# W1 and W3 by one level of Strassen's scheme over two halves of the tokens, W2 summed over pairs of row tiles, in a cross-attention and gated-FFN kernel

## The chip, the cores and the metric

The kernel runs on one core of a Trainium2 chip. Its time is the device time of that core in microseconds (us), the median of several executions. The engines are named as in the profile: PE is TensorE (PEld its weight loads), DVE VectorE, ACT ScalarE, POOL GpSimd, SP the queue that issues most DMAs. ACTq is ACT's instruction queue, which issues the transposing DMAs.

## What is computed

```
x = x + xattn(layernorm(x), ctx, ctx)       # x, ctx: (16, 128, 1024), 8 heads, weights 128x128
x = x + ffn(layernorm(x))                   # 2048 tokens of 1024

def ffn(x):                                 # hidden = 2752 = 21.5 x 128
    W1, W3 = dequant(w1, s1), dequant(w3, s3)   # 2752 x 1024, 4-bit, groups of 64
    W2 = dequant(w2, s2)                        # 1024 x 2752
    a = einsum('bsd,hd->bsh', x, W1)
    b = einsum('bsd,hd->bsh', x, W3)
    return einsum('bsh,dh->bsd', silu(a) * b, W2)
```

Each packed integer holds two signed 4-bit values, and `dequant` is a shift, a mask with sign and a product with the group's scale. The FFN's operands are split into an fp16 high part and an fp16 low part, and each product is three fp16 matmuls (high by high, high by low, low by high).

## The kernel before

**Attention.** Sixteen batches go through a software pipeline, one `att_step` each. PE runs, in this order, `scores` of batch b, `project_k` and `project_vq` of b+1, `wo_prob` of b, `attend` of b. DVE has the maxima, the statistics of two layernorms (`stats_1` of b+2, `stats_2` of b-1), the reciprocals (`invert`), the copies of k and q out of PSUM and the residual. ACT has eight exponentials, `copy_v`, `copy_wop`, the two normalisations and `x_high`, the fp16 high part of the FFN's input; POOL has `rstd_1`, `rstd_2`, `scale_prob` (the product with the reciprocals, which `wo_prob` waits for) and `x_low`. ACT then issues one transposing DMA of 2048 fp16 columns a batch (`turn_x`), and a plain DMA puts the result in its place in `xT`. ctx comes from DRAM one batch at a time, into two buffers. Once, `partition_all_reduce` on POOL finds the largest scale over all partitions; the weights are scaled by powers of two from it.

**FFN.** The hidden rows are tiles of 128, 21 whole ones and a last half one that holds rows of W1 and W3 together. For each tile three weight tiles (W1, W3, W2; 128x1024 each) are loaded, unpacked and scaled on DVE (`unpack`, `scale_weights`), split into high and low on POOL (`split`), and transposed by a DMA from ACT's queue (`weight_slot`). PE multiplies the tile with four groups of 512 tokens (`gate_up`: W1 and W3, 8 blocks of 128 along K, three matmuls each), and between these runs `down` of the previous tile: for each of 32 units (128 tokens by 512 outputs) three matmuls into a PSUM bank, which DVE adds into `acc` (`add_y`, 672 times). `acc` holds all 16 batches in SBUF. Every engine's program loops over pairs of tiles. Semaphores carry each wait; every engine works through its own list in order. A tile has 192 + 96 = 288 matmuls of 512 columns, the end tile 96 + 64, all 6208.

Of the kernel before, what the change touches and what calls it, by code (L numbers as in the profile page):

```python
# [5 lines left out]
def bass_xattn_ffn_kernel(nc, x, ctx_in, wq, bq, wk, bk, wv, bv, wo, bo, w1, s1, w2, s2, w3, s3, out):  # L6

# [8 lines left out]
    P = 128  # L16
# [21 lines left out]
    HSH = 13
    TINY = 2.0 ** -40
    WARM = 28  # L40

    with ExitStack() as stack:
# [20 lines left out]
        wT = sb("wT", [P, 4, P], fp32)  # L63
        bq_row = sb("bq_row", [P, P], fp32)
        bk_row = sb("bk_row", [P, P], fp32)
# [22 lines left out]
        gate_dve = sb("gate_dve", [P, 1], fp32)  # L88
        gate_pool = sb("gate_pool", [P, 1], fp32)
# [4 lines left out]
        def part(n, count, dt=fp32):  # L94
            view = shared[:, n * L:(n + count) * L]
            return view if dt is fp32 else view.bitcast(dt)

        ctx = [part(0, 1), part(1, 1)]
        vbuf = [part(2, 1), part(3, 1)]
        xn, qT, kT, prob, wop, x2 = (part(n, 1) for n in range(4, 10))  # L100

        x2_16 = xT[:, B - 1].rearrange("p h k s -> p (h k s)")
        turned = xT[:, B - 2].rearrange("p h k s -> p (h k s)")
        x2_16_last = part(1, 1, fp16)
        w_nat = part(9, 1)
        h_hi = [part(0, 1, fp16), part(1, 1, fp16)]
        h_lo = [part(2, 1, fp16), part(3, 1, fp16)]
        silu_sb = [part(4, 1)[:, 0:TW], part(4, 1)[:, TW:2 * TW]]  # L110
        h32 = [part(5, 1)[:, 0:TW], part(5, 1)[:, TW:2 * TW]]
        w13 = [w13_even[:, :], part(6, 2, fp16)]
        w2T = [part(8, 1, fp16), part(9, 1, fp16)]

        def w13_at(slot, which, half):
            o = (2 * which + half) * L
            return w13[slot][:, o:o + L]
# [936 lines left out]
```

## Time and profile before

| | |
|---|---|
| median of 3 runs | 1559.31 us (1559.2 to 1560.83) |
| span of the profiled execution | 1555.7 us, first to last instruction |
| the profiled execution against the runs | the runs' median is 3.6 us above the span: what lies around the span |
| busy: PE, DVE, ACT, POOL | 1532.7, 863.0, 258.7, 430.3 us |
| granted TensorE clock, mean | 0.996 |
| share of the DMA engines' time: the transposing queue, the other | 15.8%, 9.7% |

A matmul's record runs on after the next one has begun, so the cost of one is the distance between two starts, not the recorded duration. The rows further down carry the start, the duration and, in brackets, what the engine waited for.

### The profile page before, as it was taken

To read this page: it belongs to the slowest core of one execution; us is meant where nothing else is said; L and a number is where in the kernel's file an instruction comes from. 1 tells how busy PE (TensorE), PEld (TensorE's weight loads), DVE (VectorE), ACT (ScalarE), POOL (GpSimd) and SP (SyncE) were. 2 spreads that over 40 slices of the span, in tenths; PEclk is the share of its full clock that TensorE was granted. 3 is DMA by queue.
4 is the path that set the end of the run, shared out by engine and by line. 5 is a ranking of instruction groups with operands and counts; after the bars stand their busy time and mean duration, and the time that the engine had idled before them with its cause. 6 is when DMAs were issued, how large, how long until landed. Compare 5 with 4: busy or idle time off the path is not lost.

```text
span 1555.7 us, 21345 instructions
## 1 busy us (share of the span) xinstructions
PE 1532.7 (99%) x7598; PEld 765.6 (49%) x7598; DVE 863.0 (55%) x1358; ACT 258.7 (17%) x550; POOL 430.3 (28%) x407
## 2 busy tenths in 40 slices
PE   8799999999999999999999999999999999999998
PEld 7689954444444444444444444444444444444442
DVE  6698744555464555554645555545555555464435
ACT  5578730000010101010101010101010101010110
POOL 2465454222131222221312223222222131222200
PEclk9899999999999999999999999999999999999999
DMA  6466652212121212121212121212121121120114
GB/s 187 119 180 194 155 128 60 45 41 45 34 51 24 54 30 44 40 44 34 51 24 54 30 44 41 44 34 51 24 54 30 37 47 40 38 45 19 28 54 176
DMA packets 220733, 96.09 MB, mean 62 GB/s; under 512 B 190368, under 2 KB 212640, under 8 KB 220704
## 3 DMA queue, kind: packets, MB, share of 16 engines
q10 hardware_dynamic: 171072, 50.08, 15.8%
q1 hardware_dynamic: 49632, 45.63, 9.7%
q8 instruction: 17, 0.28, 0.1%
q14 instruction: 12, 0.10, 0.0%
HBM read 37.49 MB, written 8.39 MB: 29 GB/s over the span
## 4 chain that ended last, share of the span: by engine, by line
PE 95%; issue 2%; DVE 1%; DMA 1%; POOL 0%; ACT 0%; ACTq 0%; DVEq 0%; POOLq 0%
PE bank L660 19%; PE bank L661 19%; PE bank L662 19%; PE bank L692 10%; PE bank L693 9%; PE bank L694 9%; PE bank L633 2%; PE bank L645 1%; PE bank L611 1%; PE bank L598 1%; PE bank L622 1%; PE bank L607 1%; PE bank L699 1%; DMA shared<-in_L_xattn_Wo_dram 0%; PE bank L698 0%
## 5 line engine op out<-in xcount | busy, mean ns | idle before, releaser
L918 DVE SCALAR_TENSOR_TENSOR acc<-bank,y_scale,acc 128x512 f32<-128x512 f32 x672 | 499.0, 750 | 595.3 <-PE bank L694 572.0
L365 POOL TENSOR_TENSOR shared<-shared 128x512 f16<-128x512 f32 x84 | 120.8, 1439 | 895.4 <-ACT shared L521 895.4
L660 PE MATMUL bank<-xT,w_even 128*128 128x512 f16 x704 | 266.8, 379 | 1.0 <-DMA w_even<-w_nat 1.0
L662 PE MATMUL bank<-xT,w_even 128*128 128x512 f16 x704 | 266.8, 379 | 0.0
L661 PE MATMUL bank<-xT,w_even 128*128 128x512 f16 x704 | 266.8, 379 | 0.0
L692 PE MATMUL bank<-shared 128*128 128x512 f16 x672 | 255.2, 380 | 0.1
L660 PE MATMUL bank<-xT,shared 128*128 128x512 f16 x672 | 254.9, 379 | 0.0
L661 PE MATMUL bank<-xT,shared 128*128 128x512 f16 x672 | 254.7, 379 | 0.0
L662 PE MATMUL bank<-xT,shared 128*128 128x512 f16 x672 | 254.7, 379 | 0.0
L693 PE MATMUL bank<-shared 128*128 128x512 f16 x672 | 254.7, 379 | 0.0
L694 PE MATMUL bank<-shared 128*128 128x512 f16 x672 | 254.7, 379 | 0.0
L515 ACT ACTIVATE shared<-bank,a_scale 128x512 f32<-128x512 f32 x84 | 57.7, 687 | 1046.1 <-PE bank L662 1046.1
L358 POOL TENSOR_TENSOR w_nat<-q_int,w_nat 128x1024 f16<-128x1024 f32 x65 | 138.5, 2130 | 5.4
L900 DVE TENSOR_TENSOR q_int<-q_int,s_sb 128x1024 f32<-128x1024 int32 x65 | 118.1, 1818 | 7.8
L692 PEld LDWEIGHTS bank<-shared 128*128 128x128 f16 x672 | 65.6, 98 | 93.5 <-DVE acc L918 16.9
L660 PEld LDWEIGHTS bank<-xT,w_even 128*128 128x128 f16 x704 | 68.9, 98 | 84.1 <-issue 1.2
L662 PEld LDWEIGHTS bank<-xT,w_even 128*128 128x128 f16 x704 | 68.9, 98 | 83.1
L661 PEld LDWEIGHTS bank<-xT,w_even 128*128 128x128 f16 x704 | 68.9, 98 | 82.8
L660 PEld LDWEIGHTS bank<-xT,shared 128*128 128x128 f16 x672 | 65.7, 98 | 80.9 <-issue 3.4
L694 PEld LDWEIGHTS bank<-shared 128*128 128x128 f16 x672 | 65.7, 98 | 79.3
L662 PEld LDWEIGHTS bank<-xT,shared 128*128 128x128 f16 x672 | 65.7, 98 | 79.3
L661 PEld LDWEIGHTS bank<-xT,shared 128*128 128x128 f16 x672 | 65.8, 98 | 77.5
(79 smaller groups left out, 1153.4 us busy)
## 6 DMA issues: line engine op xcount, KB each, us to landing
raw<-in_L_ffn_w_dram SPq DMA_DIRECT2D x109, 128.0 KB, 2.2
acc<-in_x_dram SPq DMA_DIRECT2D x16, 512.0 KB, 4.4
shared<-in_ctx_dram SPq DMA_DIRECT2D x16, 512.0 KB, 3.7
out_dram<-acc SPq DMA_DIRECT2D x16, 512.0 KB, 2.6
xT<-xT ACTq DMA_DIRECT2D x14, 512.0 KB, 3.9
raw<-in_L_ffn_w_dram SPq DMA_DIRECT2D x21, 256.0 KB, 3.0
shared<-w_nat ACTq DMA_TRANSPOSE x43, 4.3
w_even<-w_nat ACTq DMA_TRANSPOSE x22, 4.3
```

Of the source, the lines that this page charges most:

```text
L358: nc.gpsimd.tensor_tensor(w_nat16[:, slot, 1, :], f, w_nat16[:, slot, 0, :], ALU.subtract).then_inc(s_wlo, 1)
L365: nc.gpsimd.tensor_tensor(h_lo[at[1]][:, o:o + TW], h32[t % 2], h_hi[at[1]][:, o:o + TW], ALU.subtract).then_inc(s_hlo, 1)
L515: nc.scalar.activation(silu_sb[t % 2], a_ps[t % 2][:, :], ACT.Silu, scale=a_scale[:, 0:1]).then_inc(s_silu, 1)
L633: mm = nc.tensor.matmul(wop_ps[hf][:, cols(h)], prob[:, cols(hf * HH + h)], wT[:, 3, :], start=True, stop=True)
L660: nc.tensor.matmul(dst, w_hi, x_hi, start=(k == 0), stop=False)
L661: nc.tensor.matmul(dst, w_hi, x_lo, start=False, stop=False)
L662: return nc.tensor.matmul(dst, w_lo, x_hi, start=False, stop=(k == K - 1))
L692: nc.tensor.matmul(dst, hi[:, tok], w2_at(at[1], 0, odd), start=True, stop=False)
L693: nc.tensor.matmul(dst, hi[:, tok], w2_at(at[1], 1, odd), start=False, stop=False)
L694: mm = nc.tensor.matmul(dst, lo[:, tok], w2_at(at[1], 0, odd), start=False, stop=not and_last)
L900: nc.vector.tensor_tensor(w, q, s, ALU.mult).then_inc(s_wf, 1)
L918: nc.vector.scalar_tensor_tensor(out=a, in0=y, scalar=y_scale[:, 0:1], in1=a, op0=ALU.mult, op1=ALU.add).then_inc(s_acc, 1)
```

## The change

**Tokens in two halves.** The 22 tiles of hidden rows are gone through twice, once for batches 0 to 7 and once for 8 to 15: 44 steps (`NS`). `acc` holds eight batches; the residual goes to DRAM (`x_res`) and comes back, and the second half's transposed input is kept in DRAM (`x_half`) until its turn.

**Strassen (Winograd's form).** In a step, the two weight tiles (W1, W3) by the two halves of K, times the two halves of K by two groups of 512 tokens, is a 2x2 by 2x2 block product. It is done in 7 block products of 4 x 3 matmuls, not 8: `p1, p6, p2, p5, p7, p3, p4`. For it the weights are combined on DVE (`combine_w`, four sums of 512 columns, before the split), the inputs on POOL (`combine_x`, once a pair of batches, in attention), and the products are summed on the way out of PSUM: `copy_p1` on ACT, `add_t2, add_t3, add_c22, add_c12, add_c21` on DVE. The high half of the input (`x_high_even`, `x_high_odd`: 1024 and 2560 columns a pair) moves from ACT to DVE; the low halves on POOL are 1024 and 2560 columns too; the transposes are 7168 columns a pair. The weights are prepared in parts x, y (1024 columns) and z (1536), high on ACT (`w_high`), low on POOL (`w_low`), and W2 likewise (`w2_high`, `w2_low`).

**W2 over pairs.** `down` adds two row tiles, six matmuls, in one PSUM bank of five; one `add_y` for them, 352 in all. In step n the units of pair n//2 - 1 run between the products, the first eight in an even step, the other eight in the odd step.

**The rest.** The program is written out without loops; the largest scale goes through DRAM (`s_top`) instead of `partition_all_reduce`; the small gate instructions of DVE and POOL are gone.

```diff
-            def gate_up(at, t, piece):
...
-                for k in range(2 * part_of, 2 * part_of + 2):
-                    mm = product(dst, w13_at(at[1], m, 0)[:, cols(k)], w13_at(at[1], m, 1)[:, cols(k)], t, k)
+            def product(n, m, dst, first):
+                wj, xj = OPERANDS[m]
+                if n == NT:
+                    pe.wait_ge(half_in[xj], 16)
+                for k in range(HH):
+                    mm = multiply(n, dst, wj, xj, k, first and k == 0, k == HH - 1, more=not first)
+                mm.then_inc(s_p[m], 1)
...
+            def ffn_step(n):
+                for s, form in enumerate((p1, p6, p2, p5, p7, p3, p4)):
+                    form(n)
+                    units(n, s, 2 if s == SLOTS - 1 else 1)
...
+            def turn_odd(p):
+                act.wait_ge(s_xlo_o, p + 1)
...
+                    act.wait_ge(half_out, 16 * (2 * (p - NP) + 1))
...
+                    if b == 15:
+                        keep_half(NP, False)
...
-            pool.wait_ge(s_smax, 5)
-            nc.gpsimd.partition_all_reduce(smax_all[:, :], smax[:, :], P, bass.bass_isa.ReduceOp.max).then_inc(s_smax_all, 1)
+                        sp.dma_start(s_top, smax[:, :]).then_inc(s_top_out, 16)
+                        sp.wait_ge(s_top_out, 16)
+                        sp.dma_start(top_row, s_top.rearrange("(a p) n -> a (p n)", a=1).to_broadcast([P, 3 * P])).then_inc(s_top_in, 16)
...
+            def x_high_odd(p):
+                dve.wait_ge(s_t, 3 * p + 3)
+                after(dve, turn_o, 16 * p)
+                nc.vector.tensor_copy(x16[:, 2:7, 0, :], xc[:, 3:8, :]).then_inc(s_xhi_o, 1)
```

On DVE, in an FFN step before (one of four groups of tokens; L918 is `add_y`, L910 `make_h`, L883 and L884 `unpack`, L900 the scaling), between two runs of sums there stood:

```order
L918 SCALAR_TENSOR_TENSOR acc<-bank,y_scale,acc 128x512 [waits s_y]
L908 REGISTER_ALU
L910 SCALAR_TENSOR_TENSOR shared<-bank,h_scale,shared 128x512 [waits s_hlo,s_silu]
L867 ISA
L883 TENSOR_SCALAR q_int<-raw 128x4x2x64 [waits s_wlo,raw_in0]
L884 TENSOR_SCALAR q_int<-raw 128x4x128
```

On DVE, over the border of two FFN steps, now (L1185 is `add_y`, here the last two of the old step; L1155 `add_c21`, L1166 `make_h` of group 0, L1120 and L1121 `unpack_2`, L1099 to L1104 `combine_w`, L1129 `scale_2`, L1136 `add_t2`):

```order
L1185 SCALAR_TENSOR_TENSOR acc<-bank,y_scale,acc 128x512 [waits s_y] x2
L1155 TENSOR_TENSOR tmp<-bank,tmp 128x512 [waits s_t2,s_p4]
L1166 SCALAR_TENSOR_TENSOR tmp<-tmp,h_scale 128x512 [waits s_c21,s_silu0]
L1120 TENSOR_SCALAR mix<-bias_w 128x4x2x64 [waits s_wlo_2,raw2_in]
L1121 TENSOR_SCALAR mix<-bias_w 128x4x128
L1099 TENSOR_TENSOR att<-att 128x512 [waits s_wlo_z,s_w3,s_w1]
L1100 TENSOR_TENSOR att<-att 128x512
L1102 TENSOR_TENSOR att<-att 128x512 [waits s_wy]
L1104 TENSOR_TENSOR att<-att 128x512 [waits s_sum]
L1185 SCALAR_TENSOR_TENSOR acc<-bank,y_scale,acc 128x512 [waits s_y]
L1129 TENSOR_TENSOR mix<-mix,s_sb 128x1024 [waits s_unp2]
L1136 TENSOR_TENSOR tmp<-bank,tmp 128x512 [waits s_hlo0,s_p6,s_t1]
```

The sum that PE's p5 waits for (L1136) and the product from which the last half of h is made (L1166) both stand behind the last `add_y` of the step before. On PE the same border, in an even step, now (L863 to L865 end the last unit, L820 to L822 are p1, L847 to L849 the first half of unit 0 and the second L863 its second half, which needs h of the step before):

```order
L863 MATMUL bank<-mix 128x512
L864 MATMUL bank<-mix 128x512
L865 MATMUL bank<-mix 128x512
L820 MATMUL bank<-xT,w_even 128x512 [waits s_silu0,w_in_x]
L821 MATMUL bank<-xT,w_even 128x512
L822 MATMUL bank<-xT,w_even 128x512
...
L847 MATMUL bank<-mix 128x512 [waits s_acc,s_hlo0,w_in_2]
L848 MATMUL bank<-mix 128x512
L849 MATMUL bank<-mix 128x512
L863 MATMUL bank<-mix 128x512 [waits s_hlo0,w_in_2]
```

p1 is twelve matmuls. Before, `down` read an h that was a whole tile old; now the second half of unit 0 reads one whose last operation on DVE comes after the last unit of the step before. On ACT, attention's batch 12, now (L545 the exponentials, L577 `turn_odd`, L535 `copy_v`, L581 the normalisations, L552 `copy_wop`):

```order
L545 ACTIVATE att,rsum<-bank,nmax 128x128 x3
L577 DMA_TRANSPOSE mix<-mix 128x40x128 [waits half_out,s_xlo_o]
L535 ACTIVATE att<-bank,bv_col 128x512 [waits s_att,s_v] x2
L581 ACTIVATE mix<-acc,nb,rstd 128x1024 [waits s_nb2,s_xlo_o,s_t]
L552 ACTIVATE att<-bank 128x512 [waits s_att,s_wop] x2
```

The transpose has moved nowhere but is 5120 columns long in every second batch, and from batch 12 on it waits for a store to `x_half`, with `copy_v` of the next batch behind it.

## Rows read from the trace of the kernel before

**Rows 1.** Windows: us, busy time and instructions of each engine, clock, DMA.

```profile
120.00:180.00 60.00, 60.00 (x469) 54.26 (x468) 49.99 (x142) 48.86 (x135) 31.91 (x42) 1.00 0.67 186
600.00:1000.00 400.00, 399.97 (x1846) 179.36 (x1845) 216.04 (x288) 33.94 (x52) 98.77 (x83) 1.00 0.19 40
```

**Rows 2.** Timeline, an FFN group: start, duration, engine, line, operation, idle before.

```profile
722.83 0.38 PE L694 MATMUL bank<-shared 128*128 128x512 f16 x1
723.05 0.38 PE L660 MATMUL bank<-xT,w_even 128*128 128x512 f16 x1
723.25 0.75 DVE L918 SCALAR_TENSOR_TENSOR acc<-bank,y_scale,acc 128x512 f32<-128x512 f32 x1 [1.19 <-PE bank L694]
...
725.86 0.74 DVE L910 SCALAR_TENSOR_TENSOR shared<-bank,h_scale,shared 128x512 f32<-128x512 f32 x1
726.79 0.63 ACT L521 ACTIVATE shared<-shared 128x512 f16<-128x512 f32 x1 [1.56 <-DVE shared L910]
727.49 1.16 POOL L365 TENSOR_TENSOR shared<-shared 128x512 f16<-128x512 f32 x1 [10.02 <-ACT shared L521]
```

**Rows 3.** Timeline, PE and POOL around the reduction over partitions.

```profile
42.90 1.95 PE L611 MATMUL bank<-wT,shared 128*128 128x128 f32 x16
55.39 3.77 PE L633 MATMUL bank<-wT,shared 128*128 128x128 f32 x16 [10.54 <-POOL shared L311]
...
45.45 0.38 POOL L379 PARTITION_ALL_REDUCE smax_all<-smax  x1 [5.73 <-issue]
```

**Rows 4.** Timeline, DVE and POOL operations that overlap, in the FFN.

```profile
711.67 1.15 POOL L365 TENSOR_TENSOR shared<-shared 128x512 f16<-128x512 f32 x1 [9.87 <-ACT shared L521]
711.75 2.16 DVE L900 TENSOR_TENSOR q_int<-q_int,s_sb 128x1024 f32<-128x1024 int32 x1
...
758.62 1.22 DVE L900 TENSOR_TENSOR q_int<-q_int,s_sb 128x1024 f32<-128x1024 int32 x1
758.74 2.12 POOL L365 TENSOR_TENSOR shared<-shared 128x512 f16<-128x512 f32 x1 [10.05 <-ACT shared L521]
```

**Rows 5.** Groups by line, window 600 to 1000: count, busy us, mean ns.

```profile
L358 POOL TENSOR_TENSOR w_nat<-q_int,w_nat 128x1024 f16<-128x1024 f32 x19 | 40.4, 2129 | 1.6
L884 DVE TENSOR_SCALAR q_int<-raw 128x512 int32<-128x512 int32 x19 | 8.0, 420 | 0.0
```

**Rows 6.** Single lines: ns min/median/max of a DVE sum and of the transposes' issue.

```profile
L935 DVE TENSOR_TENSOR shared<-shared x4: 685/685/685, 1497.9 to 1533.3; 64x512 f16<-64x512 f32 x4
L821 DVE TENSOR_TENSOR shared<-bank,bk_row x32: 657/660/693, 10.2 to 187.5; 128x512 f32<-128x512 f32 x32
L504 ACTq DMA_TRANSPOSE w_even<-w_nat x22: 1332/1834/2447, 191.6 to 1411.7; - x22
```

**Rows 7.** Timeline, one batch of attention, from its `scores` to the next.

```profile
139.64 1.95 PE L622 MATMUL bank<-shared 128*128 128x128 f32 x16
142.64 1.88 ACTq L452 DMA_TRANSPOSE xT<-xT  x1
144.70 1.26 ACT L417 ACTIVATE shared<-bank,bv_col 128x512 f32<-128x512 f32 x2 [0.25 <-issue]
144.79 0.66 DVE L821 TENSOR_TENSOR shared<-bank,bk_row 128x512 f32<-128x512 f32 x1
144.95 2.04 POOL L311 TENSOR_TENSOR shared<-shared,rinv 128x512 f32<-128x512 f32 x2
146.71 1.95 PE L633 MATMUL bank<-wT,shared 128*128 128x128 f32 x16
147.81 0.60 ACT L436 ACTIVATE shared<-bank 128x512 f32<-128x512 f32 x1 [0.71 <-PE bank L633]
149.50 1.06 ACT L444 ACTIVATE xT<-shared 128x1024 f16<-128x1024 f32 x1 [0.21 <-issue]
150.35 1.95 PE L622 MATMUL bank<-shared 128*128 128x128 f32 x16
```

**Rows 8.** Page: share of the transposing queue; an issue: count, KB, us to landing.

```profile
q10 hardware_dynamic: 171072, 50.08, 15.8%
shared<-in_ctx_dram SPq DMA_DIRECT2D x16, 512.0 KB, 3.7
```

More of the change, by code:

```diff
@@ L107, in bass_xattn_ffn_kernel, with kb @@
[L107 to L117, printed above, removed]
-        def w2_at(slot, half, odd):
-            return w2T[slot][:, half * L:(half + 1) * L].rearrange("p (m r c) -> p r m c", m=MB, r=2)[:, odd]
+        def kb(t, first, count):
+            return t[:, first * KB:(first + count) * KB]
@@ L276, in _ @@
+            for m in range(BH):
+                store(1, m)
+            for m in range(BH):
+                sp.wait_ge(out_done[m], 32)
         @block.gpsimd
@@ new lines, in ffn_step @@
+            def ffn_step(n):
+                if n > 0:
+                    h_low(n - 1, 0)
+                if n + 1 < NS and n > 0:
+                    w_low(n + 1, "y")
+                    if not is_end(n + 1):
+                        w_low(n + 1, "z")
+                if n > 0:
+                    w2_low(n)
+                if n + 2 < NS:
+                    w_low(n + 2, "x")
+                if n == 0:
+                    w2_low(n)
+                h_low(n, 1)
+            rstd_1(0)
@@ new lines, in _ @@
+            rstd_1(1)
+            for b in range(B):
+                if b > 0:
+                    rstd_2(b - 1)
+                scale_prob(b)
+                if b + 2 < B:
+                    rstd_1(b + 2)
+                if b == 4:
+                    normalise_scales()
+                if b >= 2 and b % 2 == 0:
+                    x_low_even(b // 2 - 1)
+                    combine_x(b // 2 - 1)
+                if b >= 3 and b % 2 == 1 and b < B - 1:
+                    x_low_odd((b - 3) // 2)
+                if b in (6, 7, 8):
+                    w_low(0, "xyz"[b - 6])
@@ L410, in _, with copy_v @@
+            for part in "xyz":
+                w_low(1, part)
+            rstd_2(B - 1)
+            x_low_odd(B // 2 - 2)
+            x_low_even(B // 2 - 1)
+            combine_x(B // 2 - 1)
+            x_low_odd(B // 2 - 1)
+            for n in range(NS):
+                ffn_step(n)
         @block.scalar
         def _(act):
-            def copy_v(at):
-                b = num(at)
+            def copy_v(b):
                 for hf in range(2):
@@ new lines, in _ @@
+            last = B - 1
+            maxes(last)
+            stats_2(last - 1)
+            invert(last, 0)
+            invert(last, 1)
+            weights_13(1, 0)
+            weights_13(1, 1)
+            combine_w(1)
+            x_high_odd(2 * NP - 2)
+            add_t2(0)
+            residual(last)
+            stats_2(last)
+            x_high_even(2 * NP - 1)
+            for n in range(NS - 1):
+                if is_end(n):
+                    end_step(n)
+                else:
+                    ffn_step(n)
@@ L1033 @@
+            end = NS - 1
+            add_c21(end - 1)
+            make_h(end - 1, 0)
+            unpack_2(end)
+            scale_2(end)
+            units(end, 0, 3)
+            make_h(end, 0)
+            make_h(end, 1)
+            h_low_end(end, 0)
+            h_low_end(end, 1)
+            units(end, 3, 5)
+            for u in range(UNITS):
+                add_y(NS // 2 - 1, u)
 _INS = ['x', 'ctx_4096', 'L0_xattn_Wq', 'L0_xattn_bq', 'L0_xattn_Wk', 'L0_xattn_bk', 'L0_xattn_Wv', 'L0_xattn_bv',
```

1404 lines of the change are left out of this document (822 added, 582 removed).

## The prediction

> **What bounds the kernel now.** I read the windows first. From 600 to 1000 us PE is busy throughout and starts 1846 matmuls, one every 400/1846 = 0.2167 us; DVE works 54% of that stretch, POOL 25% [rows 1]. So the FFN is bound by the number of matmuls. From 120 to 180 us PE is again full, but DVE is at 83%, ACT at 81%, and one batch takes 150.35 - 139.64 = 10.71 us [rows 1, 7]: attention is bound by PE with DVE and ACT close behind. Then the timelines, for what a handover costs. The last matmul of a unit is followed by another 0.22 us later, and DVE starts 0.20 us after that [rows 2]. DVE to ACT takes 0.19 us, ACT to POOL 0.07. Last, where PE did stand: 10.54 us behind the reduction over partitions, after which 16 matmuls took 3.77 us for the usual 1.95 [rows 3].
>
> Of operations that overlap, one matters here. The scaling on DVE, 1024 columns, takes 1.22 us alone and 2.16 when a POOL operation began just ahead: it ended 1.09 us after POOL's; and the reverse, POOL's 1.15 became 2.12 [rows 4]. The sums that read PSUM show nothing of the kind (657 to 693 ns over 32 of them [rows 6]). So operations of DVE with all operands in SBUF and those of POOL take turns. The Trainium skill (SBUF — State Buffer, section "Who interferes with whom") calls the shared ports an exclusive lock held for the whole instruction, and by it the copies and shifts of one source on DVE take it too; the change adds both kinds on both engines. Rows 4 bear it out for the two-source kind.
>
> **Term 1, matmuls: -109.2 us.** Before, a whole tile has 192 matmuls for W1 and W3; now 2 halves x 7 products x 12 = 168. 21 tiles x 24 = 504 fewer, and the end tile and W2 keep theirs (2080 for W2 in both). 504 x 0.2167 = 109.2.
>
> **Term 2, the reduction: -12.3.** 10.54 of waiting and 3.77 - 1.95 of slow restart [rows 3]. The way through DRAM is two small DMAs of some 3.7 us each [rows 8], while DVE needs the result two batches later; load of batch 4 waits behind them, 1 us at most, which I leave out.
>
> **Term 3, even steps: +34.** A step is 84 + 48 = 132 matmuls, 28.6 us. Let 0 be the start of p1. The last unit ended there, so add_y starts at 0.20 and lets go at 0.85; add_c21 (0.66 [rows 6]) to 1.5; make_h, two SBUF operands, 0.69, to 2.25; ACT's high half 0.63 from 2.45 to 3.1; POOL's low half 1.15 [rows 2, 4] from 3.15, or from 3.65 if combine_w's first sum has the port, to 4.3 or 4.8; PE about 0.15 later. PE has p1 (2.6) and three matmuls, so it is there at 3.25. Stall 1.2 to 1.7; I take 1.7, as unpack_2 and combine_w stand ready on DVE. 20 such steps: 34 (24 to 34).
>
> **Term 4, odd steps: +6.** DVE after make_h: unpack_2 (2 x 0.42), four sums (0.69), a POOL operation between them (1.15), add_y, then the W2 scaling, which finds POOL in its part y (2.13 [rows 5]) until 9.1, so 9.1 to 10.25, then add_t2 to 10.9. p5 wants it at 2.6 + 1.3 + 2.6 + 1.3 + 2.6 + 1.3 = 11.7: 0.65 us to spare. add_t3, by the same bookkeeping with w_low z (3.2) and w2_low between, ends at 19.55 for p3 at 19.5; add_c22 at 23.45 for 23.4. So 0.3 us per odd step; even ones have term 3's delay as slack. Lower end 0. Upper end: one more POOL operation ahead of each, 2.1, or 42 over 20 steps. Totals leave room: DVE's 30-odd operations come to 18 to 19 us of 28.6, ACT's to 8 plus four transposes (9216 columns, at 1.83 us per 2048 [rows 6] 8.3 us). Transposes in sum cost the DMA engines 15.8% of the span over 81 of 2048 columns (and 14 plain copies) [rows 8], under 3 us each, so 13 of 28.6 us: hidden.
>
> **Term 5, attention, batches 2 to 11: +15, and the weights: +6.** turn_odd, 5120 columns, holds ACT's queue 2.5 x 1.83 = 4.6 us from 142.64 on [rows 6, 7], to 147.2; copy_v started at 144.70, so it is 2.5 us late; ACT had 0.7 to spare before copy_wop [rows 7]. About 2 us per pair of batches (0 if ACT catches up by the 1.06 us of x_high it no longer has, 3 if the issue takes 2.45 per 2048). x_high_odd comes on DVE just as POOL is in scale_prob: it gets the port between the halves, and the second half of scale_prob, done at 146.99 where PE wants it near 147.6, moves by its length. No row has a copy of 2560 columns: between 1.4 and 2.1 us from the shift's 0.42 per 512 [rows 5], 3.4 at a sum's rate [rows 6]. I take 1.4 to 2.1, so 1 us. The skill (VectorE: DVE Perf Modes, "Mode 2×_2P") gives fp32 copies in SBUF two elements a cycle, which would be 1.4 us. Five pairs x 3 = 15 (5 to 25). POOL itself: 5632 columns a pair at 2.13 us per 1024 are 11.7 us, before 4.3; with 31.91/60 busy [rows 1] it reaches about 9.5 of 10.7 us a batch, full but not over. The first weights cost DVE 2 x (0.84 + 1.22) + 2.7 = 6.8 us in batches 4 to 6, where it idles 10/60 x 10.7 = 1.8 each, and each part waits for POOL: +6 (3 to 10).
>
> **Term 6, batches 12 to 15: +17.** turn_odd of batch 12 waits for the first store to x_half. That store is the last of SP's list for batch 15, behind the load of ctx that waits for V of batch 13, and a residual. V is done some 5.3 us into the step; three DMAs of 512 KB, the first landing after 3.7 us [rows 8] and each further one 1.6 later, end near 12; the transpose is issued then, 4.6 us, and copy_v(13) is at 17 where PE wants it at 7.1: 9 us. Batch 14 waits likewise for the store behind the residual (4 us), batch 15 for the 1.3 MB one (4 us, on copy_p1). Range 5 to 30.
>
> **Term 7, from attention to FFN: +33.** From the end of the last attend: POOL has w_low z until 6, then x_low_odd of pair 6 (2560 columns, 5.3 us) until 12.4, then x_low_even 2.1 and combine_x 4.3. DVE has the unpacking and scaling for step 2 ahead of add_t3(0), each turn behind one of these; add_t3 ends near 20.8, where p3 wants it at 7.8: 13 us. Then x_high_odd, x_low_odd (5.3), unpack_2(0) at 33, scale, add_c21, make_h, unpack_2(1), combine_w, scale, add_t2(1) near 46, where p5(1), after the first delay, wants it at 34 less some overlap: together 29 us. Before, PE had no such stretch. Two long gaps restart slowly, 1.8 each [rows 3]: 33 (18 to 40).
>
> **Term 8, the middle: +5.** At step 22 p1 waits for make_h of the end tile, which follows its last add_y (2.5), and unit 0 for h_low_end behind combine_w (2.6). Reloads of xT and acc have 20 us and more and are hidden.
>
> Sum: -109.2 - 12.3 + 34 + 6 + 15 + 6 + 17 + 33 + 5 = -5.5. 1555.7 - 5.5 = 1550.2, and 3.6 around the span: 1554 us, 0.3% below.
>
> **The rivals.** (a) The forecast, costs nearly eating the saved matmuls: 1538 to 1568, chance 0.42. (b) Slower: the port. If DVE loses one more POOL operation (2.1 us) on its way to add_t2 or add_t3 in the odd steps, its 0.65 us are gone; 20 x 2 us more give 1590 (1568 to 1600). For it: rows 4, and POOL's 12 us per step against 25% now; against: the unlocked sums from PSUM lie between. It decides from a chain over 11.7 us on. 0.26. (c) Clearly faster: the one-off terms 5 to 7 are half hidden, since ACT and DVE have gained slack (no x_high, no gates) and delays of three queues overlap: 71 becomes 35, 1518 (1505 to 1538). For it: I added delays that may lie under one another. 0.24. (d) Attention is bound by DMA: residual stores, longer transposes, x_half; DMA is at 0.67 there now [rows 1] and three DMAs per batch for two: +20, 1574. 0.08.
>
> **How the numbers follow.** 0.2% (3 us) is about what a measurement tells from no change. Faster: (c) and 0.6 of (a), 0.50; same: 0.10; slower: 0.40. The range holds (a), most of (b) and (d), and the near part of (c): 1520 to 1592; (a) alone 1538 to 1568.
>
> **What the profile after would show.** Term 1: 5704 FFN matmuls at 0.217 us. Term 3: a wait of 1.2 to 1.7 us of PE on L863 for POOL's h_low in every even step, and a pair of steps of 59.2 us. Term 4: waits on L820 for DVE's L1136, L1141, L1146 under 0.5 us; 2 us would be rival (b). Terms 5, 6: batches of 10.7 and 12 to 14 us in turn, one near 20 at batch 12. Term 7: two PE gaps of 10 us and more after attention, and p1 of step 2 some 58 us after the last attend. Wrong if steps in mid-FFN are not 29.6 us on average, or if attention's end moves by more than 15 us from what terms 2, 5 and 6 give (+26).

## The result, and the profile after

The changed kernel takes 1608.7 us (median; 1607.42 to 1611.74) against 1559.26 for the one before beside it: a ratio of 1.0317 with an interval of 1.0303 to 1.033. It is 3.2% slower, where 0.3% less was forecast and the range ended at 1592. The profiled execution has a span of 1609.6 us; PE is busy 1449.9 us, 82.8 less than before, and stands idle 159.7 us, where it was 23.0.

Windows of the changed kernel: us, busy time and instructions of PE, PEld, DVE, ACT and POOL, clock, DMA share, GB/s. The second row answers to the first of [rows 1], the last to the second.

```profile
0.00:60.00 60.00, 52.54 (x385) 46.95 (x386) 37.67 (x89) 32.27 (x92) 20.24 (x34) 0.94 0.60 169
120.00:180.00 60.00, 42.04 (x288) 37.31 (x288) 45.71 (x87) 28.20 (x84) 40.42 (x34) 0.86 0.76 171
280.00:340.00 60.00, 16.37 (x64) 6.63 (x63) 27.71 (x27) 7.12 (x9) 28.46 (x14) 0.67 0.93 241
600.00:900.00 300.00, 292.83 (x1355) 132.03 (x1353) 257.62 (x284) 78.37 (x91) 136.46 (x62) 1.00 0.63 113
600.00:1000.00 400.00, 377.21 (x1724) 167.32 (x1722) 329.43 (x368) 101.16 (x117) 173.81 (x78) 0.98 0.70 139
```

The body of the FFN (600 to 900) is nearly full. The losses lie before 340 us and just ahead of 950. The first window also holds the one early gain: 385 matmuls, not 327. PE's waits, in us in total, times, and the longest:

```profile
PE bank L798 <- ACT att L535: 39.0, 8, 12.2
PE bank L820 <- ACT tmp L647: 37.8, 2, 36.7
PE bank L863 <- POOL mix L485: 28.4, 20, 1.4
PE bank L768 <- DVE acc L1044: 16.7, 3, 6.2
PE bank L820 <- DVE tmp L1162: 15.6, 1, 15.6
```

L863 for L485 is the wait in even steps (term 3). L798 is `wo_prob`, which waits for ACT's `copy_v` (L535); L768 is `project_k`, behind DVE's `residual` (L1044). The two long waits of L820 are at the handover and in the middle. I cut the span at two points that every version has: the end of the last `attend`, and p1 of step 2.

| | attention ends | p1 of step 2, after that | from there to the end |
|---|---|---|---|
| before | 210.3 | | |
| forecast (span 1550.2) | 236.3 | 58 | 1255.9 |
| measured (span 1609.6) | 275.9 | 78.9 | 1254.8 |

The two columns in the middle miss by 39.6 and 20.9 us. The last is right within 1.1 us, but by luck: in it the even and odd steps cost 31 us where 40 were forecast, and the middle 15.6 where 5 were.

**What stands in front of copy_v.** ACT's timeline in attention, start and duration; ACTq rows are the issue of a DMA:

```profile
140.93 8.35 ACTq L577 DMA_TRANSPOSE xT<-mix  x1
149.39 1.27 ACT L535 ACTIVATE att<-bank,bv_col 128x512 f32<-128x512 f32 x2 [7.06 <-issue]
...
213.03 6.02 ACTq L577 DMA_TRANSPOSE mix<-mix  x1
219.16 1.27 ACT L535 ACTIVATE att<-bank,bv_col 128x512 f32<-128x512 f32 x2 [13.29 <-issue]
```

And the row of L577 over the whole run (ns: shortest, median, longest), with its landing:

```profile
L577 ACTq DMA_TRANSPOSE xT<-mix x4: 6009/7195/9812, 73.9 to 173.8; - x4
L577 ACTq DMA_TRANSPOSE mix<-mix x4: 5902/6102/10223, 213.0 to 315.7; - x4
...
DMA to landing us min/median/max: 7.9/11.6/20.4
```

The prediction had 4.6 us for this issue, 2.5 times the 1.83 of a transpose of 2048 columns [rows 6]. It takes 5.9 at least. ACT does nothing else meanwhile, `copy_v` comes at its end, and PE goes on 0.8 us later. In batches 4 and 6, with 6.0 us of issue, PE waits 1.96 and 1.26. In batches 8 and 10 the issue takes 8.35 and 9.81, and PE waits 6.39 and 9.40; in batch 12 the issue waits for a store too, and PE waits 12.17:

```profile
150.22 3.60 PE L798 MATMUL bank<-bias_w,att 128*128 128x128 f32 x16 [6.39 <-ACT att L535]
219.99 3.75 PE L798 MATMUL bank<-bias_w,att 128*128 128x128 f32 x16 [12.17 <-ACT att L535]
```

Sixteen matmuls took 3.5 to 3.75 us after each of the last three, not the 1.95 of [rows 7]: the granted clock, 1.00 in this stretch before, averages 0.86 in 120 to 180, and the 3.75 against 1.95 are close to the two levels of 1.2 and 2.4 GHz. So each gap costs up to 1.8 us more than it is long. Of the 109.2 us of matmuls taken away, PE's busy time fell only by 82.8; of the other 26 some 18 are matmuls that ran at the lower level (by the distances between starts, 30 us above the usual distance here and 12 in the kernel before).

**The handover.** ACT, from the end of attention to the 36.66 us gap:

```profile
315.69 10.22 ACTq L577 DMA_TRANSPOSE mix<-mix  x1
325.96 1.06 ACT L632 ACTIVATE mix<-mix 128x1024 f16<-128x1024 f32 x1 [13.84 <-issue]
329.25 2.33 ACTq L641 DMA_TRANSPOSE mix<-mix  x1
331.68 5.70 ACTq L627 DMA_TRANSPOSE w_even<-att  x1
...
338.01 0.58 ACT L647 ACTIVATE tmp<-bank 128x512 f32<-128x512 f32 x1
...
338.65 0.61 PE L820 MATMUL bank<-xT,att 128*128 128x512 f16 x1 [36.66 <-ACT tmp L647]
```

`copy_p1` of step 1 (L647) needs 0.58 us, and stands behind three transposes, 18.3 us of issue. They fill the second part of the gap. Its first 13.7 us (302.0 to 315.7) pass ahead of them, on the way to the last long transpose: `silu_1` comes at 302.08, behind 12.2 us of earlier issues, DVE's `x_high_odd` starts at 303.49, POOL's low half ends at 311.40, and a store to `x_half` is issued at 312.58, which the transpose waits for.

**The middle**, ACT ahead of step 22. While seven loads of 1 MB bring xT back, three transposes (of 16, 24 and 16 blocks of 128 columns) take 5.21, 7.96 and 9.10 us to issue, and the last is ahead of `silu_1` (L662), from which the end tile's h (L1162) is made:

```profile
921.83 5.21 ACTq L627 DMA_TRANSPOSE w_even<-att  x1
...
935.36 9.10 ACTq L641 DMA_TRANSPOSE mix<-mix  x1
944.56 0.69 ACT L662 ACTIVATE tmp<-bank,a_scale 64x512 f32<-64x512 f32 x1 [8.23 <-issue]
```

**The body** is as forecast. The same matmul waits the same 1.43 us in each even step, and a pair of steps takes 711.00 - 652.42 = 58.58 us (59.2 forecast):

```profile
652.42 0.38 PE L863 MATMUL bank<-mix 128*128 128x512 f16 x1 [1.43 <-POOL mix L485]
711.00 0.38 PE L863 MATMUL bank<-mix 128*128 128x512 f16 x1 [1.43 <-POOL mix L485]
```

### The profile page after: what moved, and what is told of

Same layout as the page of the kernel before. It is cut to its first block, busy times and chain, and to the rows that moved or that the text cites. A ratio compares the mean times of both kernels' runs of the same rounds, so it can differ in the third digit from the quotient of the medians.

```text
span 1609.6 us, 19139 instructions
## 1 busy us (share of the span) xinstructions
PE 1449.9 (90%) x7094; PEld 737.3 (46%) x7094; DVE 1274.8 (79%) x1568; ACT 464.9 (29%) x750; POOL 740.9 (46%) x409
## 4 chain that ended last, share of the span: by engine, by line
PE 73%; DVE 7%; ACTq 4%; issue 4%; POOL 4%; DMA 4%; ACT 3%; SPq 1%; DVEq 0%; POOLq 0%
PE bank L820 14%; PE bank L821 14%; PE bank L822 14%; PE bank L847 4%; PE bank L863 4%; PE bank L848 4%; PE bank L849 4%; PE bank L865 4%; PE bank L864 4%; ACTq L627 2%; POOL mix L485 2%; DMA x_half<-mix 2%; PE bank L798 1%; ACTq L577 1%; ACT att L545 1%
## 5 line engine op out<-in xcount | busy, mean ns | idle before, releaser
L474 POOL TENSOR_TENSOR att<-att 128x1024 f16<-128x1024 f32 (+1 forms) x127 | 356.5, 2820 | 214.7 <-ACT att L614 214.7
L1185 DVE SCALAR_TENSOR_TENSOR acc<-bank,y_scale,acc 128x512 f32<-128x512 f32 x352 | 261.6, 745 | 155.7 <-PE bank L865 136.9
L485 POOL TENSOR_TENSOR mix<-tmp,mix 128x512 f16<-128x512 f32 x84 | 113.7, 1353 | 469.9 <-ACT mix L677 469.9
L820 PE MATMUL bank<-xT,att 128*128 128x512 f16 x592 | 225.7, 381 | 36.8 <-ACT tmp L647 36.7
L820 PE MATMUL bank<-xT,w_even 128*128 128x512 f16 x616 | 235.0, 382 | 25.0 <-DVE tmp L1162 15.6
L822 PE MATMUL bank<-xT,w_even 128*128 128x512 f16 x616 | 234.9, 381 | 0.0
L614 ACT ACTIVATE att<-att 128x1024 f16<-128x1024 f32 (+1 forms) x127 | 151.4, 1195 | 261.6 <-DVE att L1078 148.8
L821 PE MATMUL bank<-xT,att 128*128 128x512 f16 x592 | 225.6, 381 | 0.0
L822 PE MATMUL bank<-xT,att 128*128 128x512 f16 x592 | 225.4, 381 | 0.0
L1078 DVE TENSOR_TENSOR att<-att,s_sb 128x1024 f32<-128x1024 int32 x84 | 152.7, 1818 | 1.5
L863 PE MATMUL bank<-mix 128*128 128x512 f16 x320 | 121.2, 379 | 28.4 <-POOL mix L485 28.4
L847 PE MATMUL bank<-mix 128*128 128x512 f16 x352 | 133.6, 379 | 0.0
L848 PE MATMUL bank<-mix 128*128 128x512 f16 x352 | 133.4, 379 | 0.0
L849 PE MATMUL bank<-mix 128*128 128x512 f16 x352 | 133.4, 379 | 0.0
L865 PE MATMUL bank<-mix 128*128 128x512 f16 x320 | 121.2, 379 | 0.0
L864 PE MATMUL bank<-mix 128*128 128x512 f16 x320 | 121.2, 379 | 0.0
L1069 DVE TENSOR_SCALAR att<-raw 128x512 int32<-128x512 int32 x84 | 119.9, 1428 | 0.0
L478 POOL TENSOR_TENSOR mix<-mix 128x1024 f16<-128x1024 f32 x44 | 101.1, 2297 | 18.3 <-ACT mix L632 18.1
L820 PEld LDWEIGHTS bank<-xT,att 128*128 128x128 f16 x592 | 58.2, 98 | 108.9 <-ACT tmp L647 37.2
L1129 DVE TENSOR_TENSOR mix<-mix,s_sb 128x1024 f32<-128x1024 int32 x44 | 106.9, 2429 | 0.1
```

What stands on the lines that cost most here:

```text
L474: nc.gpsimd.tensor_tensor(v[:, :, 1, :], wf(n)[:, first:first + count, :], v[:, :, 0, :], ALU.subtract).then_inc(s_wlo[part], 1)
L820: nc.tensor.matmul(dst, w_hi, x_hi, start=first, stop=False, skip_group_check=more)
L821: nc.tensor.matmul(dst, w_hi, x_lo, start=False, stop=False, skip_group_check=more)
L822: return nc.tensor.matmul(dst, w_lo, x_hi, start=False, stop=last, skip_group_check=more)
L847: nc.tensor.matmul(dst, hi, w2_at(2 * p, 0, odd), start=True, stop=False)
L848: nc.tensor.matmul(dst, hi, w2_at(2 * p, 1, odd), start=False, stop=False)
```

## The experiments

The theory (Q): the issue of the long transposes on ACT's in-order queue, with `copy_v`, `copy_p1` and `silu_1` behind it, is what the forecast mis-sized. The rivals: (P) the transfers and the traffic slow attention wherever their issue stands; and, for single pieces, a slow conversion on DVE, the wait for the store to `x_half`, and the reloads. Times are to be read beside this: attention's end moved by some 10 us between executions in which nothing ahead of it differed (275.9 and 276.5 in two programs with the same attention, 265.4 in a third), so a profile alone proves no difference under 10 us there.

**1. The scale through DRAM, in the kernel before.**

```diff
-            pool.wait_ge(s_smax, 5)
-            nc.gpsimd.partition_all_reduce(...)
+            sp.wait_ge(s_smax, 5)
+            sp.dma_start(s_top, smax[:, :]).then_inc(s_top_out, 16)
+            sp.wait_ge(s_top_out, 16)
+            sp.dma_start(top_row, ...).then_inc(s_top_in, 16)
```

> The kernel before with one part of the change alone: the largest scale goes through DRAM instead of the reduction over partitions on POOL. My term 2 says 12.3 us less (10.5 of PE's wait and 1.8 of slow restart): ratio 0.992. If the detour through DRAM holds up the load of batch 4 or the powers on DVE, it gives back some of it: 0.995 to 1.0.

Measured: 1555.63 us, ratio 0.9973 (0.9958 to 0.9989), in the range for a detour that gives some of it back. Attention ends at 206.4, 3.9 us earlier, not 12.3. SP's and PE's timelines:

```profile
21.38 0.44 SPq L220 DMA_DIRECT2D shared<-in_ctx_dram  x1
37.62 0.33 SPq L267 DMA_DIRECT2D s_top<-smax  x1
39.69 0.32 SPq L270 DMA_DIRECT2D q_int<-s_top  x1
40.41 0.38 SPq L218 DMA_DIRECT2D acc<-in_x_dram  x1
...
49.32 3.68 PE L643 MATMUL bank<-wT,shared 128*128 128x128 f32 x16 [3.93 <-ACT shared L427]
```

SP waits for the maxima with the next batch's loads behind it, so its queue stands from 21.8 to 37.6 us. x of that batch is issued at 40.41, and DVE is idle until 46.75. The 10.54 us wait of [rows 3] became one of 3.93, with its slow restart (3.68), and two of 2.6 and 0.7.

**2. The last sum of a step moved behind c21 and h.**

```diff
-                units(n, 6, 2)
+                units(n, 6, 1)
...
                 if n > 0:
                     make_h(n - 1, 0)
+                if n > 0 and not is_end(n - 1):
+                    units(n - 1, 7, 1)
```

> The changed kernel with one order changed on DVE: the last add_y of a step stands behind add_c21 and make_h of group 0. Term 3's chain (add_y, c21, make_h, ACT, POOL, PE) gets 1.3 us shorter, the 20 waits of 1.43 us before unit 0 fall to under 0.2, and the kernel gains 20 x 1.3 = 26 us (ratio to the kernel before from 1.032 to 1.015). If these waits only uncover the next one (add_t2 or add_t3 late by the port), less than 10 us is gained.

Measured: 1576.74 us (executions from 1567.32 to 1579.72), ratio 1.0077 (1.0044 to 1.011), 32 us less than the changed kernel. The waits of L863 went from 28.4 us to 1.3, and PE is full:

```profile
600.00:900.00 300.00, 300.00 (x1391) 135.52 (x1389) 256.14 (x292) 80.93 (x93) 130.95 (x61) 1.00 0.65 121
```

Two starts of one sum, a step apart:

```profile
658.92 0.68 DVE L1141 TENSOR_TENSOR tmp<-bank,tmp 128x512 f32<-128x512 f32 x1
687.44 0.69 DVE L1141 TENSOR_TENSOR tmp<-bank,tmp 128x512 f32<-128x512 f32 x1
```

A step takes 687.44 - 658.92 = 28.52 us, which is 132 matmuls of 0.216. So term 3 is 58.58 - 2 x 28.52 = 1.5 us a pair, 31 us in 20; term 4 is nothing; and the rival of the port is out, with DVE 85% busy.

**3. All transposes from SP's queue.** ACT issues none; the functions and their waits move as they are. Two things come with it: the stores to `x_half` of the first pairs stand a batch or so earlier, and loads and transposes now follow each other in one list.

```diff
-                if b >= 3 and b % 2 == 1:
-                    turn_even((b - 3) // 2)
-                if b >= 4 and b % 2 == 0:
-                    turn_odd((b - 4) // 2)
...
                 for b in range(2, B):
                     load_x(b)
...
+                    turns(b - 2)
                     load_ctx(b)
```

> The changed kernel with all transposing DMAs issued from SP's list instead of ACT's, stores to x_half two batches earlier in that list. Theory Q (ACT's in-order queue stands while a long transpose issues, 6 to 10 us, and copy_v, copy_p1, silu_1 stand behind it): the 39 us of PE's waits for copy_v, most of the 36.7 us before p2(1) and the 15.6 us at step 22 go, 60 to 80 us in all, ratio 0.98 to 0.995. Rival P (DVE and POOL under the port lock are what is late, the copies on ACT only seem to be): the waits move to scale_prob, residual and add_t3, and less than 25 us is gained, ratio above 1.015.

Measured: 1573.53 us, ratio 1.0077 (1.0056 to 1.0098), between the two expectations. PE's waits and SP's row of the long transposes:

```profile
PE bank L847 <- DVE tmp L1163: 35.4, 2, 29.1
PE bank L795 <- DVE acc L1071: 17.6, 3, 7.5
PE bank L795 <- DMA att<-in_ctx_dram: 8.8, 4, 4.0
```

```profile
L343 SPq DMA_TRANSPOSE xT<-mix x4: 6012/6060/7447, 67.7 to 164.6; - x4
```

The wait of `wo_prob` for `copy_v` is gone, attention ends at 240.4 (30.1 after before, where 26 had been forecast for the change), 25 to 36 us earlier than in the executions told above, and the wait in the middle is 5.1 us, which is term 8. The same transposes move as much data as ever, so P, by which it does not matter where the issue stands, falls for attention. How much of the gain is the free queue of ACT, how much the shorter issue (6.0 to 7.4 us) and how much the loads that no longer run beside a transpose was not separated. But the handover took it back: p1 of step 2 comes 86.3 us after attention, not 78.9. DVE waited there for W2 of step 1, whose load stood behind the long transpose, two more transposes and four other loads on the now longer queue:

```profile
285.21 6.00 SPq L343 DMA_TRANSPOSE mix<-mix  x1
298.23 0.67 SPq L279 DMA_DIRECT2D bias_w<-in_L_ffn_w_dram  x1
...
306.92 0.43 DVE L1147 TENSOR_SCALAR mix<-bias_w 128x512 int32<-128x512 int32 x1 [27.51 <-DMA bias_w<-in_L_ffn_w_dram]
```

**4. No reload of the second half's input.** The loads of xT from `x_half` are left out, so the second half computes with the first half's input.

> The changed kernel without the seven loads of the second half's transposed input (the second half multiplies the first half's input again: part of the computation is left out), so that at step 21 and 22 only the usual DMAs run. If the DMA engines' load makes the transposes' issue long, the issues of 5.2, 8.0 and 9.1 us there fall to 2 to 3 us, PE's wait of 15.6 us before p1(22) falls to the 2.5 us of my term 8, and the kernel gains 14 to 16 us. If the wait is ACT's and DVE's own order at the end tile, it stays above 10 us.

Measured: 1591.86 us, ratio 1.0203 (1.0178 to 1.0228), 17 us less than the changed kernel. From p1 of step 2 on it is 1243.9 us, 10.9 less, and the wait at step 22 is 4.99 us, not 15.62. The other 6 us stand ahead of what the edit touches: its attention ended at 265.4, in the scatter told above. The three transposes that took 5.21, 7.96 and 9.10 us to issue take 1.94, 3.62 and 3.26. So the reloads cost about 11 us, by lengthening the issue of the transposes beside them.

**5. The conversion of five blocks as four and one.**

```diff
-                nc.vector.tensor_copy(x16[:, 2:7, 0, :], xc[:, 3:8, :]).then_inc(s_xhi_o, 1)
+                nc.vector.tensor_copy(x16[:, 2:6, 0, :], xc[:, 3:7, :])
+                nc.vector.tensor_copy(x16[:, 6:7, 0, :], xc[:, 7:8, :]).then_inc(s_xhi_o, 1)
```

> The changed kernel with the conversion to f16 of the odd batch's five blocks (128x2560, 2.81 us on VectorE, 1.10 ns a column) written as two, of four blocks and of one. The conversion of two blocks (128x1024) took 0.68 us at its shortest, 0.67 ns a column. Theory L (a form with a longer source is slow as such): the four blocks take about 2.2 us, the one 0.4 to 0.6, the time does not move (1607 to 1611). Rival M (five blocks miss a fast mode that four have): four blocks in 1.3 to 1.4 us, one in 0.4, in all about 1.0 us less in each of 8 pairs, six of them inside attention; 3 to 8 us less, 1601 to 1606.

Measured: 1605.43 us, ratio 1.0286 (1.0267 to 1.0305), whose interval touches that of the result: 3 us or nothing. The time lies in M's range, L had 1607 at the least. First the row of the changed kernel, then the two of this one:

```profile
L1055 DVE CAST mix<-mix x8: 2808/2809/2819, 59.6 to 303.5; 128x2560 f16<-128x2560 f32 x8
```

```profile
L1055 DVE CAST mix<-mix x8: 1218/1720/3157, 57.7 to 296.5; 128x2048 f16<-128x2048 f32 x8
L1056 DVE CAST mix<-mix x8: 415/1258/2341, 58.8 to 297.7; 128x512 f16<-128x512 f32 x8
```

Four blocks take 1.22 us at their shortest, so M was right on the mode. But the fast form varies up to 3.16 us beside POOL, where the slow one took 2.81 each time; the medians add up to 2.98, and nothing is gained per pair.

**6. The long transpose at the end of ACT's batch.**

```diff
                 exps(b)
                 if b >= 3 and b % 2 == 1:
                     turn_even((b - 3) // 2)
-                if b >= 4 and b % 2 == 0:
-                    turn_odd((b - 4) // 2)
                 if b + 1 < B:
                     copy_v(b + 1)
...
                     norm_1(b + 2)
+                if b >= 4 and b % 2 == 0:
+                    turn_odd((b - 4) // 2)
```

> The changed kernel with one line of ScalarE's list moved: the long transpose of a pair (40 blocks) is issued at the end of a batch, behind copy_v, norm_2, copy_wop and norm_1, and no longer ahead of copy_v. Theory Q (39 us of TensorE's waits for copy_v are the issue of this transpose, 6 to 10 us on ScalarE's in-order queue): the waits of L798 for copy_v fall from 39.0 us to under 8; the transpose now stands ahead of the next batch's exponentials, ahead of which ScalarE sat idle 3.4 to 3.6 us, so that 2.5 to 6 us of each of six issues come back there as waits for the exponentials; last matmul of attention 10 to 28 us earlier, time 1582 to 1600. Rival P (the transfers themselves and the traffic around them slow attention, wherever the issue stands): attention ends within 6 us of where it did, 1603 to 1612.

Measured: 1609.64 us, ratio 1.0322 (1.03 to 1.0345): no change, as P had it. The waits for `copy_v` fell to 27.9 us in 4, not under 8; those left stand in the next batch, behind the weights' and the even pair's transposes (9.3 us at 161, 11.1 at 227). Attention ended at 269.5, and `copy_p1` of step 0 came 8.8 us late, where it had been 1.1. A likely reason, not tested, is how full ACT is in the changed kernel between 120 and 210 us: 43.6 us busy and eight issues of 34.3 together, 78 of 90 us. On a queue so full an issue moved within it is only late elsewhere. Experiment 3, which took the issues off this queue, is what tells Q from P; this one does not.

**7. The first half store one batch earlier.**

```diff
-                    if b == 15:
+                    if b == 14:
                         keep_half(NP, False)
```

> The changed kernel with the store of the fifth pair's even half issued one batch earlier on the sync queue (at b = 14, not 15). In the trace the longest wait for copy_v, 12.2 us at 219.99, stands behind a long transpose issued late in batch 12. Theory W (this wait is the transpose's wait for the store that frees the buffer, as term 6 of the prediction says): the 12.2 us shrink to 5 to 7, time 1600 to 1605. Rival I (the issue itself is 6 us long, and the store's landing is not what it waits for): the wait stays at 10 to 12, time 1607 to 1611.

Measured: 1601.53 us, ratio 1.0249 (1.0212 to 1.0286), 7 us less by the medians and 11 by the ratios, with a wide interval (executions from 1593.8 to 1605.1). The wait of batch 12 went from 12.17 to 7.40 us, where experiments 2, 4 and 5, with the store in its old place, have 11.9 to 12.1. Of it, then, about 5 were the wait for the store, the rest the issue (8.5 us here). W had the wait at 5 to 7, and I at 10 to 12; both parts are real. The waits of the later batches did not move (3.08 and 4.57 became 2.86 and 4.57).

**8. Queue, sum and the handover's order together.** Experiments 2 and 3, and on SP's list (the old lines of the two loads, further down, go):

```diff
             keep_half(NP + 2, False)
+            load_w2(0)
...
             keep_half(NP + 2, True)
+            load_w2(1)
             turn_even(2 * NP - 1)
...
+            turn_w2(0)
             keep_half(NP + 3, False)
             turn_odd(2 * NP - 1)
             turn_w(2, "x")
-            turn_w2(0)
```

> Three things together: all transposes from the sync queue (that alone: profiled span 1571.8), the last sum of an output tile behind c21 and h (that alone: 31.6 us off the 20 pairs of steps, 30.08 to 28.50 us for an even step), and at the handover from attention to the feed-forward part W2's loads for steps 0 and 1 some 10 to 30 us earlier on the sync queue, ahead of the fifth and the seventh pair's last transposes, with W2's first transpose ahead of the last long one. If the gains add: 1571.8 - 31.6 = 1540, and of the 27.5 us that VectorE waited for W2's second load at 306.9 and the 5.2 for its first 15 to 25 us more: 1515 to 1527, a ratio to before of 0.97 to 0.98. Rival: without the 1.4 us waits the steps are bound by another engine next (VectorE was busy 86% of the body), or at the handover the loads are short of bandwidth and not of a place in the queue (DMA share 0.93 there): 1535 to 1550.

Measured: 1539.47 us, ratio 0.9863 (0.9841 to 0.9884), the first version below the kernel before, but short of the 1515 to 1527 of full addition. The order gave 23.4 us up to p1 of step 2 (62.9 after attention, not 86.3; the sum's new place changes nothing there, as p1 came 78.8 after attention in experiment 2 and 78.9 in the changed kernel). Then a wait of 14.82 us of L890 for W2's transpose took part of it back: that stood on SP behind a pair of weight transposes whose issue took 14.06 us, since one of them waited for POOL, POOL for DVE, and DVE 5.6 us for W2's third load.

**9. Loads first.** Experiment 8 with more moves on SP's list. Not shown: two of the loads of acc and the last store to `x_half` go behind the first step's transposes.

```diff
                     load_x(b)
+                    load_ctx(b)
...
                     turns(b - 2)
-                    load_ctx(b)
...
             keep_half(NP + 3, False)
+            load_w2(2)
             turn_odd(2 * NP - 1)
```

> The fastest version so far (1539.5) with two changes on the sync queue: in attention each context load stands ahead of the turn of that batch (TensorE had waited 10.6 us in 5 for the context there), and at the handover W2's third load stands ahead of the seventh pair's last long turn, with two of the loads of acc and the last store to x_half behind the first step's turns (TensorE had waited 14.8 us for W2's second transpose, which was issued behind a 14.1 us stretch of the queue, in which VectorE waited 5.6 us for W2's third load). If the place in the queue is what was late: 6 to 8 us less in attention and 8 to 12 at the handover, 1520 to 1527. Rival: the transfers share one supply (DMA share 0.93 to 0.99 there), so what goes first only makes the rest later: 1534 to 1540.

Measured: 1519.89 us, ratio 0.9739 (0.9723 to 0.9755): 2.6% faster than the kernel before and 5.6% than the changed one. Attention ends at 232.2 (243.6 in experiment 8); the 10.6 us in 5 waits of PE for ctx are gone, and the rest of this difference may be scatter. The longest of PE's waits that are left:

```profile
PE bank L799 <- DVE acc L1075: 17.4, 3, 8.7
PE bank L851 <- DVE tmp L1167: 11.3, 2, 6.2
PE bank L851 <- ACT tmp L701: 10.4, 1, 10.4
```

**10. The same with the first weights' work spread over one batch more** (`unpack_13(0, 1)` in batch 6, not 5, beside `scale_13(0, 1)`; `combine_w(0)` in 7, not 6; and the parts on ACT and POOL a batch later).

> The same with the first weights' work on VectorE spread over one batch more (the second unpacking a batch later, the combination a batch later), since the waits for VectorE's residual sum in batches 4 to 6 were 3.2, 3.9 and 8.5 us. If each batch can hide some 3 us of it: 3 to 7 us less than after_loads_first. Rival: each batch that is lengthened restarts TensorE at the lower clock (16 matmuls in 3.6 to 3.8 us, not 1.95), so a fourth disturbed batch costs what the longest gives back: within 2 us of after_loads_first.

Measured: 1541.35 us, ratio 0.9876 (0.9856 to 0.9895): 21 us slower than experiment 9, outside both expectations. SP's rows and one of DVE:

```profile
139.73 18.22 SPq L356 DMA_TRANSPOSE w_even<-mix  x2
159.40 0.38 SPq L237 DMA_DIRECT2D acc<-in_x_dram  x1
...
165.91 1.29 DVE L1028 BATCH_NORM_STATS2 stats<-acc 128x6 f32<-128x512 f32 x2 [7.24 <-DMA acc<-in_x_dram]
```

The weights' transposes kept their place on SP while what they wait for came a batch later. So SP held x of the next batch until 159.4, DVE's statistics waited 7.24 us for it, and PE waited for k, v and q of that batch. What spreading alone would bring stays open.

## Why the prediction was wrong

**Term 1 was right** in the body: 28.52 us per step for 132 matmuls. That a stalled PE runs its next matmuls at the lower clock was counted in terms 2 and 7 alone. It happened after every gap of 3 us and more, and in part after one of 1.96 us: 16 matmuls took 2.87 us. The terms below hold some 20 us of it.

**Term 2 was mis-sized**: 3.9 us gained, not 12.3. I wrote that the load of batch 4 waits behind the two small DMAs, 1 us at most. It waits for the maxima too, on which SP stood for 16 us (experiment 1). That is the gain in the kernel before; in the changed one it was not measured by itself.

**Terms 3 and 4 were right, or nearly**: 31 us for 34, nothing for 6. The upper stall of 1.7 us was 1.43, and DVE's slack in the odd steps was enough. The rival on the other side, the port, did not come in these steps. The port itself did, where no slack was, each time beside POOL's `x_low_odd` (L456). In attention it held DVE's `powers` (L1211, three columns; the same operation took 0.17 us in experiment 1) and the scaling of the first weights (L1078, 1.22 us alone), and `residual` came late for PE; after attention, a shift of 512 columns (0.42 us alone):

```profile
64.94 5.04 POOL L456 TENSOR_TENSOR mix<-mix 128x2560 f16<-128x2560 f32 x1
65.91 4.10 DVE L1211 TENSOR_SCALAR smax_all<-smax_all 128x3 f32<-128x3 f32 x1
...
97.10 5.04 POOL L456 TENSOR_TENSOR mix<-mix 128x2560 f16<-128x2560 f32 x1
97.36 5.86 DVE L1078 TENSOR_TENSOR xT<-xT,s_sb 128x1024 f32<-128x1024 int32 x1
...
283.62 5.25 DVE L1069 TENSOR_SCALAR att<-raw 128x512 int32<-128x512 int32 x1
288.78 0.68 DVE L1141 TENSOR_TENSOR tmp<-bank,tmp 128x512 f32<-128x512 f32 x1
```

`add_t3` (L1141) stood behind this shift. Even so the first gap of term 7, forecast at 13 us, came to 1.3 + 7.0 = 8.3, with 1.1 more just ahead of the last `attend`.

**Terms 5 and 6 failed.** They were to be +15, +6 and +17, 38 in sum. With the 3.9 us of term 2, the end of attention at +65.6 makes them 69.5. What PE waited for, and the restarts at the lower clock, put in order (us; they add up to 73, 4 more than the shift, as some short waits stood in the kernel before too):

| | forecast | measured |
|---|---|---|
| `copy_v`, batches 4 to 10 | 10 | 19.0 |
| `scale_prob` | 5 | 1.6 |
| `residual` (the first weights in the forecast) | 6 | 16.7 |
| `copy_v`, batches 12 to 14, and `copy_p1` | 17 | 21.0 |
| slow restarts of these | 0 | 14.8 |

The step that failed in the first line, and again in terms 7 and 8, is the duration of a transpose's issue on ACT's queue. For `turn_odd` I took 2.5 x 1.83 = 4.6 us from transposes of 2048 columns. It was 6.0 in batches 4 and 6, where the wait came out as forecast (2 us a pair, 1.3 to 2.0 measured), and 8.4 to 9.8 in batches 8 and 10, where PE waited 6.4 and 9.4. The row that I read gives 1332 to 2447 ns for one size [rows 6], so its issue already depended on something other than its length. I took the median, and named 2.45 only as a bound; but even the bound makes 6.1 us, and what lengthened the issue to 8.4 and more in attention stays open. Batch 12 was forecast at 9 us and was 12.17, 5 of it the store.

Two more steps failed in attention, and they are not about ACT's queue. The first weights were forecast at +6. PE waited 16.7 us for `residual`, in 3 places, 4.8 to 6.2 each. The first of them (71.91) is ahead of any work on the weights, behind `powers` in the row above; the other two (104.69, 125.73) are behind scalings and sums of the weights that took turns with POOL, of which 5.86 for 1.22 us is the longest. Experiment 3, with ACT's queue free, left 17.6 us of these waits. And the restarts, at up to 1.8 us each, were put at nothing in terms 5 and 6.

A smaller miss in term 5 is `x_high_odd`: 2.81 us, outside the 1.4 to 2.1 of my bounds. The Trainium skill (VectorE: DVE Perf Modes, section "What auto-detection actually checks") lets that mode in only if the outermost non-unit dimensions of source and destination are both even, or equal. I had quoted the rate and not the condition. Five blocks of a strided destination are odd, and its source may run through as one piece of 2560; four blocks ran at 1.22 us. By the Trainium skill (SBUF — State Buffer, section "Who interferes with whom") a DVE operation with at most one SBUF input and outside the two-port modes does not contend with POOL. This trace agrees: the slow form took 2.808 to 2.819 us all eight times, and the fast forms of experiment 5 varied.

**Term 7 failed by the same step.** It was given twice, as 33 us in the sum and as p1 of step 2 at 58 us, and the two differ: 132 matmuls of steps 0 and 1 come after the last `attend`, 28.6 us, so 33 us put p1 at 61.6, and 58 leaves the restarts out. p1 came at 78.9, which makes the term 78.9 - 28.6 = 50.3 us: 44.9 of waits (29 forecast), the rest restarts. Until `unpack_2(0)` the bookkeeping held (33 us after attention forecast, 311.49 - 275.9 = 35.6 measured). Then came `turn_odd` with 10.2 us of issue, `w2_high` behind it, two more transposes of 8.0, and only then `copy_p1`. None of these issues was in my chain. Moving them to SP's queue did not help by itself, the stretch grew to 86.3; only with W2's loads and its first transpose moved ahead did it fall to 62.9 (experiments 3 and 8). So the issues on ACT are what `copy_p1` stood behind in the changed kernel, but taking them away uncovered W2's loads.

**Term 8 failed the same way**, in the words "reloads of xT and acc have 20 us and more and are hidden". They were hidden from PE, but not from ACT's issue of the transposes beside them. Without the reloads the wait is 4.99 us (5 forecast); with them 15.6.

Added up: -109.2 - 3.9 + 31 + 0 + 69.5 + 50.3 + 15.6 = +53.3, against 53.9 in the spans. That it fits so closely is in part luck: 36 matmuls of the FFN stand ahead of the end of attention and not 48, which is 2.6 us, and some 2 us less are left behind the last matmul. Against the forecast of -5.5 the misses are 8.4 (term 2), -9 (terms 3 and 4), 31.5 (5 and 6), 17.3 (7) and 10.6 (8).

Of the rivals, (c), that one-off delays would lie under one another, was the worst: they lay behind one another on one queue. (d), a DMA-bound attention, has in its favour that issues lengthen under traffic (experiment 4 shows it for the middle); but the same transfers from the other queue ended attention 25 to 36 us earlier (some 5 of them by the earlier store, experiment 7).

## What to carry to other kernels

Count the issue of a transposing DMA as work of the engine whose queue it stands on, by its own rows and at their upper end or above, and look at what is queued right behind it: here a 0.6 us copy waited for 6 to 18 us of issues. Before trusting a gain from fewer matmuls, follow each in-order queue, SP's too, through the handovers between stages, where loads, transposes and small copies share it. When issues move to another queue, look at what they now hold up there: experiment 3 gained in attention and lost at the handover, 8 and 9 gained by loads put first, and 10 lost 21 us to one load behind a transpose that was not ready. Before a long operation goes to POOL, look for the operations of DVE that will take turns with it, small ones too.

## What the runs showed of the hardware

- The issue of a transpose with 40 blocks of 128 took 5.9 to 10.2 us on ACT's queue and 6.0 to 7.4 on SP's, in experiment 3, where SP issued the loads as well; landing 7.9 to 20.4 us and 7.9 to 9.6. One of 16 blocks took 1.33 to 3.0 in attention, and up to 9.10 beside 1 MB loads. Why the same transpose issues faster from the queue that also issues the loads was not tried.
- A shift on DVE of 512 columns took 0.42 us alone and 5.25 beside a POOL operation of 5.21, and an operation on three columns 4.10 beside one of 5.04. By the Trainium skill (SBUF — State Buffer, "Who interferes with whom") the later of the two waits for the whole instruction of the other; this trace agrees.
- In the changed kernel a gap of PE of 3.08 us (at 236.44) was followed by 16 matmuls in 3.75 us, not 1.95, after gaps of 4.6 to 12.2 us they took 3.5 to 3.75; after one of 1.96 us they took 2.87, and after one of 1.26 us 2.02. So a wait of 3 us in attention cost 4.9.
